# Mamba-like mixer between two expert layers: expert results added in memory by the scatter

## The chip, the cores and the metric

The kernel runs on one core of a Trainium2 chip. The time is device time in microseconds (us). Before the change it is 1339.58 us, the median of 3 runs (1339.52 to 1341.41). The core has five engines that run side by side: PE (matrix products), DVE (vector), ACT (scalar functions and copies), POOL (general, issues the indirect DMAs here) and SP (issues the plain DMAs). They wait for each other by semaphores only. The 16 DMA engines serve the queues of all of them.

## The reference

2048 tokens (2 x 1024) of 512 numbers go through three residual layers. The first and the third are expert layers, the second is a state-space mixer, which the change does not touch.

```python
x = x + 0.5 * ffn(layernorm(x), gate_w, expert_w, expert_b)
x = x + mixer(layernorm(x), ...)
x = x + 0.5 * ffn(layernorm(x), gate_w, expert_w, expert_b)

def ffn(x, gate_w, expert_w, expert_b):          # 8 experts, 512 x 512 each
    logits = einsum('td,ed->te', x, gate_w)
    top_w, top_i = top_k(logits, 2)
    top_w = softmax(top_w)
    gates = zeros(T, 8); gates[t, top_i[t]] = top_w[t]
    y = einsum('td,edo->eto', x, expert_w) + expert_b[:, None, :]
    return einsum('te,eto->to', gates, y)
```

So each token needs two of the eight experts: 4096 (token, expert) pairs.

## The kernel before

The tokens' residual `xres` stays in SBUF, as 16 tiles of 128 tokens. An expert stage has four parts.

1. Normalization. The normalized rows are stored to memory (`xn_rows`, 2048 rows of 512) and transposed for the logits.
2. Routing (`choose`, `route`). DVE finds the two best experts of each token and sorts the 4096 pairs by expert into slots. Each expert's slots are rounded up to whole tiles of 128, so there are at most `MAX_SLOT_TILES` = 39 slot tiles, and all 39 are run. `table` holds the token of each slot, `place` the row to which the slot's result goes, `emap` the expert of each tile. In the first stage DVE also makes the low parts of the weights (`w_lo`), 8 instructions, the last five behind the routing; the products wait for all of them.
3. The loop over 39 slot tiles, three in flight (`U` = 3 buffers, u = 0, 1, 2). POOL gathers 128 rows of `xn_rows` into `xg` (L615); PE transposes them (L530); ACT casts them to a high part (`xg_T_hi`, L592); DVE makes the low part (L753); PE multiplies, 12 products with the high and low parts of the expert's weights (L541); DVE adds the expert's bias into `y_sb` (L762); POOL scatters `y_sb` to `pair_rows` in memory (L609). First choices go to rows 0 to 2047, second choices to rows 2048 to 4095, empty slots to rows behind. Each pair has a row of its own, so no scatter depends on another.
4. Pick-up. SP waits for all scatters and reads the 8 MB of pair rows back (`pick_up`, L444), in eight DMAs. DVE adds each pair, times its gate, to `xres` (`combine`, L784), 32 instructions. In the last stage SP stores `xres` to the output as DVE gets done (L481).

Each engine runs its instructions in the order in which they are written; nothing is reordered. POOL issues gather n and then scatter n - 5. DVE does the low part of tile n + 1 and then result n. PE does the transposition of tile n + 1 and then the products of tile n. ACT has only the casts in the loop.

Beside the first loop SP stores the split weights to memory (16 MB, `keep_experts`, L436), since the mixer needs the room. For the last stage POOL reads them back (`fetch_expert`, L430), four experts before the loop and four between its first gathers. Indirect DMAs and these fetches share POOL's queue.

## Time and profile before

| | before |
|---|---|
| median of 3 runs | 1339.58 us |
| profiled execution, and its span | 1342.69 us, 1340.7 us |
| PE busy | 1128.1 us (84%) |
| DVE busy | 1011.1 us (75%) |
| ACT busy | 544.9 us (41%) |
| POOL busy | 332.9 us (25%) |
| loop of the first stage (first product to end of the last) | 87.3 to 226.1 us |
| loop of the last stage | 1168.4 to 1300.8 us |
| bytes moved by DMA | 209.15 MB |

The span is the time on the core from the first to the last instruction; what the profiled execution takes over it lies around the span. A loop is read from the PE's instructions of line L541. "Idle before" tells what an engine waited for; the name is that of the one that came last. A DMA's landing is counted from the start of the instruction that issues it.

### The profile page before, as it was taken

The page shows a single profiled execution, that of the slowest core. Times are in us where ns is not written, and L with a number is a line of the kernel's source. Part 1 is how long each engine was busy: PE and PEld are TensorE (multiplying, and loading weights), DVE is VectorE, ACT ScalarE, POOL GpSimd, SP SyncE. Part 2 cuts the span into 40 slices and gives each one's busy share as a digit, 9 for nine tenths or more (in the row PEclk, how much of TensorE's full clock was granted, in tenths as well). Part 3 has the DMA queues.
Part 4 walks back from the last instruction along what each step waited for, and adds up shares of the span by engine and source line. Part 5 has one row for each costly group of instructions (what it writes and reads, how often), then busy time and mean ns, then how long its engine had stood idle before and what let it go on. Part 6 is the DMA issues. An engine that isn't in the chain of part 4 may idle for free.

```text
span 1340.7 us, 26540 instructions
## 1 busy us (share of the span) xinstructions
PE 1128.1 (84%) x7827; PEld 906.5 (68%) x7828; DVE 1011.1 (75%) x1620; ACT 544.9 (41%) x1248; POOL 332.9 (25%) x284
## 2 busy tenths in 40 slices
PE   5758997078768999999999999999999997499980
PEld 5636786056647787778777777777787784378860
DVE  6663333898868999998998999999989997533436
ACT  2501111036844655454645555545555455111110
POOL 1034563071001121212112112111121122256640
PEclk9999999588979999999999999999999998699995
DMA  9559654613466342433333433334324325885439
GB/s 356 212 211 409 218 163 134 227 42 110 159 204 153 84 131 80 114 88 113 104 97 94 120 92 97 104 107 110 88 93 122 85 75 193 312 318 164 164 119 374
DMA packets 111936, 209.15 MB, mean 156 GB/s; under 512 B 13710, under 2 KB 40954, under 8 KB 107542
## 3 DMA queue, kind: packets, MB, share of 16 engines
q1 hardware_dynamic: 96832, 150.86, 36.0%
q0 software_dynamic: 14784, 57.68, 12.3%
q8 instruction: 21, 0.34, 0.1%
q14 instruction: 21, 0.17, 0.0%
q10 hardware_dynamic: 278, 0.10, 0.0%
HBM read 145.67 MB, written 62.91 MB: 156 GB/s over the span
## 4 chain that ended last, share of the span: by engine, by line
PE 39%; DVE 24%; issue 9%; DMA 4%; ACT 2%; DVEq 1%; POOL 1%; SPq 0%; ACTq 0%; POOLq 0%
PE bank L1199 10%; PE bank L1105 10%; PE bank L541 7%; DVE x_c L1403 6%; PE bank L1132 3%; DVE x_c L1486 2%; DVE wts L1425 2%; DVE xres L1477 2%; PE bank L1117 2%; PE bank L1068 2%; DVE xres L784 2%; PE bank L1162 1%; PE bank L530 1%; DVE state L1467 1%; DMA pair_rows<-mix_y_sb,mix_place 1%
## 5 line engine op out<-in xcount | busy, mean ns | idle before, releaser
L1105 PE MATMUL bank<-xn_hi,w_hi 128*128 128x512 f32 x512 | 207.7, 406 | 12.8 <-DVE w_lo L1385 12.8
L1105 PE MATMUL bank<-xn_lo,w_hi 128*128 128x512 f32 x512 | 200.8, 392 | 0.0
L1105 PE MATMUL bank<-xn_hi,w_lo 128*128 128x512 f32 x512 | 200.8, 392 | 0.0
L762 DVE TENSOR_TENSOR mix_y_sb<-bank,mix_eb 128x512 f32<-128x512 f32 x78 | 54.0, 692 | 175.2 <-issue 93.4
L1199 PE MATMUL bank<-wo_hi,y_both 128*128 128x512 f32 x512 | 168.5, 400 | 2.2 <-DVE y_both L1399 1.2
L1425 DVE TENSOR_TENSOR_SCAN wts<-a_flat,ident 128x512 f32<-128x512 f32 x128 | 162.1, 1267 | 3.8 <-DMA a_flat<-a_rows 3.8
L1541 POOL TENSOR_TENSOR rs_grp<-v_grp,minus_half 128x4 f32<-128x4 f32 x32 | 69.3, 2167 | 349.2 <-DVE v_grp L1454 349.2
L592 ACT CAST mix_xg_T_hi<-bank 128x512 fp32r<-128x512 f32 x78 | 45.7, 586 | 261.7 <-PE bank L530 261.7
L1403 DVE SCALAR_TENSOR_TENSOR x_c<-x_raw,par,x_c 128x512 f32<-128x512 f32 x192 | 143.4, 761 | 10.7 <-DVE x_c L1403 0.9
L1535 POOL TENSOR_TENSOR c_ring<-c_ring,e_ring 128x512 f32<-128x512 f32 x32 | 56.8, 1775 | 321.8 <-DVE state L1467 164.1
L1105 PEld LDWEIGHTS bank<-xn_hi,w_hi 128*128 128x128 f32 x512 | 96.8, 189 | 38.1 <-DVE w_lo L1385 13.2
L615 POOL DMA_INDIRECT mix_xg<-xn_rows,mix_table x78 | 78.4, 1005 | 148.4 <-DVE mix_place L737 73.0
L1199 PEld LDWEIGHTS bank<-wo_hi,y_both 128*128 128x128 f32 x512 | 97.5, 190 | 23.4 <-DVE y_both L1399 1.6
L1105 PEld LDWEIGHTS bank<-xn_hi,w_lo 128*128 128x128 f32 x512 | 96.7, 189 | 20.8
L1327 ACT ACTIVATE x_tok<-bank,dt_tok 128x64 f32<-128x64 f32 x512 | 108.3, 365 | 5.0 <-PE bank L1117 3.4
L1105 PEld LDWEIGHTS bank<-xn_lo,w_hi 128*128 128x128 f32 x512 | 97.0, 189 | 18.4
L541 PE MATMUL bank<-mix_w_all,mix_xg_T_hi 128*128 x312 | 103.3, 413 | 3.3 <-DVE mix_y_sb L762 2.1
L1199 PE MATMUL bank<-wo_lo,y_both 128*128 128x512 f32 x256 | 100.6, 393 | 0.0
L1477 DVE SCALAR_TENSOR_TENSOR xres<-bank,rs_grp,xres 128x512 f32<-128x512 f32 x128 | 89.7, 742 | 9.7 <-POOL rs_grp L1541 9.7
L609 POOL DMA_INDIRECT pair_rows<-mix_y_sb,mix_place x78 | 77.2, 989 | 64.1 <-DVE mix_y_sb L762 55.9
L1448 DVE TENSOR_TENSOR wts<-wts,g_in 128x1024 f32<-128x1024 f32 x64 | 78.2, 1222 | 5.5 <-DVE b_dec L1437 4.6
L541 PE MATMUL bank<-mix_w_hi,mix_xg_T_hi 128*128 x156 | 65.5, 420 | 10.7 <-issue 10.7
(267 smaller groups left out, 2177.5 us busy)
## 6 DMA issues: line engine op xcount, KB each, us to landing
a_flat<-a_rows SPq DMA_DIRECT2D x128, 256.0 KB, 3.7
w_raw<-in_L_attn_W_in_dram SPq DMA_DIRECT2D x36, 256.0 KB, 3.8
mix_w_raw<-in_L_ffn_expert_w_dram SPq DMA_DIRECT2D x8, 1024.0 KB, 11.8
xn_rows<-mix_xn SPq DMA_DIRECT2D x8, 1024.0 KB, 9.1
w_parts_hi<-mix_w_hi SPq DMA_DIRECT2D x8, 1024.0 KB
w_parts_lo<-mix_w_lo SPq DMA_DIRECT2D x8, 1024.0 KB
mix_w_raw<-pair_rows SPq DMA_DIRECT2D x8, 1024.0 KB, 12.7
g_rows<-g_stage SPq DMA_DIRECT2D x16, 512.0 KB, 3.0
```

The costliest lines, as they stand in the source:

```text
L541: last = nc.tensor.matmul(out_banks[u][:], m.xg_T[px][:, u, k, :], m.weights(pw, e, k), start=(k == 0 and n == 0), stop=(k == KD - 1 and n ...
L609: nc.gpsimd.indirect_dma_start(pair_rows[:, :], bass.IndirectOffsetOnAxis(m.place[:, n:n + 1], 0), m.y_sb[:, n % U, :], None).then_inc(m.y ...
L615: nc.gpsimd.indirect_dma_start(m.xg[:, n % U, :], None, xn_rows[:, :], bass.IndirectOffsetOnAxis(m.table[:, n:n + 1], 0)).then_inc(m.xg_in ...
L1105: last = nc.tensor.matmul(banks[i % 2][:], w_grp[pw][:, i, k, :], xn[px][:, k, b.tb * BLK:(b.tb + 1) * BLK], start=(k == 0 and n == 0), st ...
L1199: last = nc.tensor.matmul(out_bank(b, i)[:], y_part[py][:, j, i * P:(i + 1) * P], wo[pw][:, j, :], start=(j == 0 and n == 0), stop=(j == C ...
L1327: last = nc.scalar.activation(x_tok[:, c, h * HD:(h + 1) * HD], half_banks[c // 2][:, first:first + HD], ACT.Copy, scale=dt_tok[:, ds(b.gr ...
L1403: ins = nc.vector.scalar_tensor_tensor(dst, src[:, k:k + BLK], w[k], dst, ALU.mult, ALU.add)
L1425: nc.vector.tensor_tensor_scan(wts[:, c, :], a_rep[:, c, :], ident4[:], 0.0, ALU.mult, ALU.add).then_inc(scan_done, 1)
L1448: nc.vector.tensor_tensor(w, w, g, ALU.mult).then_inc(wts_ready, 1)
L1477: nc.vector.scalar_tensor_tensor(row, out_bank(b, i)[:], rs_grp[:, b.par, i:i + 1], row, ALU.mult, ALU.add).then_inc(out_added, 1)
L1535: nc.gpsimd.tensor_tensor(c_ring[:, b.par, :], c_ring[:, b.par, :], e_ring[:, b.par, :], ALU.mult).then_inc(cdec_made, 1)
L1541: nc.gpsimd.tensor_tensor(rs_grp[:, b.par, :], v_grp[:], minus_half[:, 0:QT], ALU.pow).then_inc(rs_ready, 1)
```

## The change

The scatter adds in memory. Two tensors `sum_rows0` and `sum_rows1` (2048 rows, and 384 spare rows behind them) take the place of `pair_rows`. SP first stores `xres` there (`begin_sum`), and also writes something into the spare rows. Each scatter then adds its 128 rows to the tokens' rows. Empty slots go to the spare rows, 128 for each of the three buffers.

The result has to be scaled by its gate before it is added, so the gate must come with the slot. Each row of `xn_rows` grows by 16 numbers (`TAIL`): the two gates of the token and zeros, 64 bytes, stored by SP (`store_tail`) once the routing has them. The gather brings 528 numbers a row. DVE picks the first or second gate (`slot_gate`), and ACT scales `y_sb` by it (`scale`).

A token's two experts add to one row. Adding scatters to the same row must not overlap, so ACT waits ahead of scaling (`earlier_experts`) until the scatters of the two tiles before have landed: always for tiles 1, 2 and 3 (and partly 4), and later where the tile begins an expert (`first_i` is 16 there and 0 elsewhere). The third tile before has landed anyway, since it had the same buffer.

The gather now waits for the low part of the tile three before (`xg_ready`), since DVE reads the gate out of `xg`. At the end of the first stage SP reads the sums straight into `xres` (`read_back`), 4 MB. At the end of the last one a single DMA copies the sums to the output.

```diff
+TAIL = 16
+ROW = D + TAIL
...
-        out_rows = out.rearrange("b l d -> (b l) d").rearrange("(t p) d -> p t d", p=P)
-        xn_rows = nc.dram_tensor("xn_rows", [TOKENS, D], F32)
-        pair_rows = nc.dram_tensor("pair_rows", [2 * TOKENS + MAX_SLOT_TILES * P, D], F32)
+        xn_rows = nc.dram_tensor("xn_rows", [TOKENS, ROW], F32)
+        sum_rows = [nc.dram_tensor(f"sum_rows{n}", [TOKENS + U * P, D], F32) for n in range(2)]
+        sums = [rows[:, :] for rows in sum_rows]
...
-        def pick_up(sp, m):
+        def all_added(engine, m):
             for u in range(U):
-                sp.wait_ge(m.y_out[u], m.y_out_before + 16 * SLOT_LOOPS)
+                engine.wait_ge(m.y_out[u], m.y_out_before + 16 * SLOT_LOOPS)
+
+        def store_tail(sp, m):
+            sp.wait_ge(m.gate_exp, m.at(2, 2))
+            sp.dma_start(xn_rows[:, D:ROW].rearrange("(t p) c -> p t c", p=P), m.gate_tail[:]).then_inc(tail_stored, 16)
+
+        def read_back(sp, m):
+            all_added(sp, m)
             for q in range(NQ):
-                for j in range(2):
-                    first = j * TOKENS + q * BLK
-                    sp.dma_start(m.y_pick[:, j, q * QT:(q + 1) * QT, :], pair_rows[first:first + BLK, :].rearrange("(t p) d -> p t d", p=P)
-                                 ).then_inc(m.y_in[q], 16)
+                sp.dma_start(xres[:, q * QT:(q + 1) * QT, :], m.sums[q * BLK:(q + 1) * BLK, :].rearrange("(t p) d -> p t d", p=P)
+                             ).then_inc(m.y_in[q], 16)
+
+        def begin_sum(sp, m, q):
+            sp.dma_start(m.sums[q * BLK:(q + 1) * BLK, :].rearrange("(t p) d -> p t d", p=P), xres[:, q * QT:(q + 1) * QT, :]
+                         ).then_inc(sums_begun, 16)
...
+            store_tail(sp, m)
+            for q in range(NQ):
+                begin_sum(sp, m, q)
+            for n in range(2):
+                for u in range(U):
+                    first = TOKENS + u * P
+                    sp.dma_start(sum_rows[n][first:first + P, :], xres[:, u, :]).then_inc(sums_begun, 16)
             keep_experts(sp, m)
-            pick_up(sp, m)
+            read_back(sp, m)
...
+            sp.wait_ge(out_added, (BLOCKS - 1) * QT)
+            for q in range(NQ - 1):
+                begin_sum(sp, m, q)
...
+            begin_sum(sp, m, NQ - 1)
+            store_tail(sp, m)
...
-            pick_up(sp, m)
-            ends = [QT, 2 * QT, 3 * QT] + list(range(3 * QT + 1, NT + 1))
-            for a, e in zip([0] + ends, ends):
-                sp.wait_ge(m.picked, e)
-                sp.dma_start(out_rows[:, a:e, :], xres[:, a:e, :]).then_inc(all_stored, 16)
-            sp.wait_ge(all_stored, 16 * len(ends))
+            all_added(sp, m)
+            sp.dma_start(out.rearrange("b l d -> (b l) d"), m.sums[0:TOKENS, :]).then_inc(sums_begun, 16)
+            sp.wait_ge(sums_begun, 240)
...
-            with act.Fori(0, SLOT_LOOPS) as i:
+
+            def high(i, u):
+                act.wait_ge(m.turned, m.at(SLOT_STEPS, U + i * U + u + 1))
+                act.wait_ge(m.product_done, m.at(SLOT_STEPS, i * U + u + 1))
+                nc.scalar.copy(m.xg_T[HI][:, u, :, :].rearrange("p k t -> p (k t)"), turn_banks[u][:]).then_inc(m.xg_hi, 1)
+
+            def scale(i, u):
+                act.wait_ge(m.y_ready, m.at(SLOT_STEPS, U + i * U + u + 1))
+                nc.scalar.activation(m.y_sb[:, u, :], m.y_sb[:, u, :], ACT.Copy, scale=m.slot_gate[:, u:u + 1]).then_inc(m.y_scaled, 1)
+
+            def earlier_experts(i, u):
+                later = None
+                for d in range(1, U):
+                    v, turns = (u - d) % U, i + (u - d) // U
+                    if isinstance(turns, int) and turns < 0:
+                        continue
+                    if isinstance(turns, int) and turns == 0:
+                        act.wait_ge(m.y_out[v], m.y_out_before + 16)
+                        continue
+                    if later is None:
+                        later = act.value_load(m.first_i[0:1, ds(i * U + u, 1)], min_val=0, max_val=16)
+                    act.wait_ge(m.y_out[v], later + (turns * 16 + m.y_out_before))
+
+            high(0, 0)
+            high(0, 1)
+            act.wait_ge(m.table_ready, m.at(2, 2))
+            for i in range(2):
                 for u in range(U):
-                    act.wait_ge(m.turned, m.at(SLOT_STEPS, U + i * U + u + 1))
-                    act.wait_ge(m.product_done, m.at(SLOT_STEPS, i * U + u + 1))
-                    nc.scalar.copy(m.xg_T[HI][:, u, :, :].rearrange("p k t -> p (k t)"), turn_banks[u][:]).then_inc(m.xg_hi, 1)
+                    high(i + (u + 2) // U, (u + 2) % U)
+                    earlier_experts(i, u)
+                    scale(i, u)
+            with act.Fori(2, SLOT_LOOPS - 1) as i:
+                for u in range(U):
+                    high(i + (u + 2) // U, (u + 2) % U)
+                    earlier_experts(i, u)
+                    scale(i, u)
+            n = SLOT_LOOPS - 1
+            for u in range(U):
+                if u + 2 < U:
+                    high(n, u + 2)
+                earlier_experts(n, u)
+                scale(n, u)
...
-                pool.wait_ge(m.y_ready, m.at(SLOT_STEPS, U + n + 1))
-                nc.gpsimd.indirect_dma_start(pair_rows[:, :], bass.IndirectOffsetOnAxis(m.place[:, n:n + 1], 0), m.y_sb[:, n % U, :], None
-                                             ).then_inc(m.y_out[n % U], 16)
+                pool.wait_ge(m.y_scaled, m.at(MAX_SLOT_TILES, n + 1))
+                if n == 0:
+                    pool.wait_ge(sums_begun, 160 if m is mixes[0] else 160 + 64)
+                nc.gpsimd.indirect_dma_start(m.sums, bass.IndirectOffsetOnAxis(m.place[:, n:n + 1], 0), m.y_sb[:, n % U, :], None,
+                                             compute_op=ALU.add).then_inc(m.y_out[n % U], 16)
 
             pool.wait_ge(m.table_ready, m.at(2, 1))
+            pool.wait_ge(tail_stored, 16 if m is mixes[0] else 32)
             for n in range(MAX_SLOT_TILES):
-                pool.wait_ge(m.turned, m.at(SLOT_STEPS, n + 1))
+                pool.wait_ge(m.xg_ready, m.at(SLOT_STEPS, n + 1))
...
+            dve.wait_ge(m.gate_exp, m.at(2, 1))
+            st.did(nc.vector.tensor_scalar(m.gate_e[:, 2, :], m.gate_e[:, 1, :], 1.0, None, ALU.add))
...
+            nc.vector.tensor_scalar(m.gate_tail[:, :, 0], m.gate_e[:, 0, :], 0.5, None, ALU.mult)
+            nc.vector.scalar_tensor_tensor(m.gate_tail[:, :, 1], m.gate_e[:, 0, :], 0.5, m.gate_e[:, 1, :], ALU.mult, ALU.mult
+                                           ).then_inc(m.gate_exp, 1)
...
+            st.did(nc.vector.tensor_scalar(m.not_second[:], chosen[1], 0.0, None, ALU.is_ge))
+            st.did(nc.vector.tensor_tensor(m.first_f[:, 1:], m.emap[:, 1:], m.emap[:, 0:MAX_SLOT_TILES - 1], ALU.not_equal))
...
-            nc.vector.tensor_tensor(m.place[:], m.taken[:, 1, :], m.taken[:, 2, :], ALU.add).then_inc(m.table_ready, 1)
-            dve.wait_ge(m.gate_exp, m.at(1, 1))
-            st.then(nc.vector.tensor_scalar(m.gate_e[:, 2, :], m.gate_e[:, 1, :], 1.0, None, ALU.add))
-            st.then(nc.vector.reciprocal(m.gate_e[:, 0, :], m.gate_e[:, 2, :]))
-            st.did(nc.vector.tensor_scalar(m.gates[:, 0, :], m.gate_e[:, 0, :], 0.5, None, ALU.mult))
-            st.did(nc.vector.scalar_tensor_tensor(m.gates[:, 1, :], m.gate_e[:, 0, :], 0.5, m.gate_e[:, 1, :], ALU.mult, ALU.mult))
+            nc.vector.tensor_scalar(m.first_i[:, 1:], m.first_f[:, 1:], 16.0, None, ALU.mult)
+            st.then(nc.vector.scalar_tensor_tensor(m.taken[:, 2, :], m.taken[:, 0, :], 0.0, spare_row[:], ALU.is_equal, ALU.mult))
+            nc.vector.scalar_tensor_tensor(m.place[:], m.taken[:, 0, :], float(TOKENS), m.taken[:, 2, :], ALU.add, ALU.add).then_inc(m.table_ready, 1)
+            dve.wait_ge(m.table_ready, m.at(2, 2))
...
+                nc.vector.scalar_tensor_tensor(m.slot_gate[:, u:u + 1], m.xg[:, u, D + 1:D + 2], m.not_second[:, ds(i * U + u, 1)],
+                                               m.xg[:, u, D:D + 1], ALU.add, ALU.min)
...
-        def combine(dve, st, m, q):
-
-            dve.wait_ge(m.y_in[q], m.y_in_before + 32)
-            for j in range(2):
-                for t in range(q * QT, (q + 1) * QT):
-                    ins = nc.vector.scalar_tensor_tensor(xres[:, t, :], m.y_pick[:, j, t, :], m.gates[:, j, t:t + 1], xres[:, t, :],
-                                                         ALU.mult, ALU.add)
-                    if j == 0:
-                        st.did(ins)
-                    else:
-                        ins.then_inc(m.picked, 1)
-                if j == 0:
-                    st.wait()
...
-                combine(dve, st, m, q)
-                dve.wait_ge(m.picked, (q + 1) * QT)
+                dve.wait_ge(m.y_in[q], 16)
...
-            for q in range(NQ):
-                combine(dve, st, mx, q)
```

ACT in the first stage, from the exponential of the gates (`gate_e`) on. `xg_T_hi` is written by the cast of a tile, `y_sb` by the scaling. Before:

```order
L587 ACTIVATE mix1_gate_e<-mix1_gate_e 128x16 [waits mix_best_ready]
L588 UNCONDITIONAL_BRANCH
L588 ISA
L591 REGISTER_ALU [waits mix_turned]
L592 CAST mix1_xg_T_hi<-bank0 128x512 [waits mix_product_done]
L590 REGISTER_ALU
L591 REGISTER_ALU [waits mix_turned]
L592 CAST mix1_xg_T_hi<-bank1 128x512 [waits mix_product_done]
L590 REGISTER_ALU
L591 REGISTER_ALU [waits mix_turned]
```

After:

```order
L609 ACTIVATE mix1_gate_e<-mix1_gate_e 128x16 [waits mix_best_ready]
L614 CAST mix1_xg_T_hi<-bank0 128x512 [waits mix_product_done,mix_turned]
L614 CAST mix1_xg_T_hi<-bank1 128x512 [waits mix_product_done,mix_turned]
L614 CAST mix1_xg_T_hi<-bank7 128x512 [waits mix_product_done,mix_turned,mix_table_ready]
L618 ACTIVATE mix1_y_sb<-mix1_y_sb,mix1_slot_gate 128x512 [waits mix_y_ready]
L614 CAST mix1_xg_T_hi<-bank0 128x512 [waits mix_product_done,mix_turned]
L618 ACTIVATE mix1_y_sb<-mix1_y_sb,mix1_slot_gate 128x512 [waits mix_y_ready,y_out0]
L614 CAST mix1_xg_T_hi<-bank1 128x512 [waits mix_product_done,mix_turned]
L618 ACTIVATE mix1_y_sb<-mix1_y_sb,mix1_slot_gate 128x512 [waits mix_y_ready,y_out0,y_out1]
L614 CAST mix1_xg_T_hi<-bank7 128x512 [waits mix_product_done,mix_turned]
L618 ACTIVATE mix1_y_sb<-mix1_y_sb,mix1_slot_gate 128x512 [waits mix_y_ready,y_out1,y_out2]
L614 CAST mix1_xg_T_hi<-bank0 128x512 [waits mix_product_done,mix_turned]
```

Ahead of each cast of tile 3 and later there is now the scaling of the tile three before, with its waits for scatters (`y_out0` to `y_out2`, one for each buffer).

POOL in the first stage, from the first gather on. Before:

```order
L615 DMA mix1_xg<-xn_rows,mix1_table 128x512 [waits mix_table_ready,mix_turned,mix_xn_stored1,mix_xn_stored0]
L615 DMA mix1_xg<-xn_rows,mix1_table 128x512 [waits mix_turned] x3
L615 DMA mix1_xg<-xn_rows,mix1_table 128x512 [waits mix_turned,mix_table_ready]
L615 DMA mix1_xg<-xn_rows,mix1_table 128x512 [waits mix_turned]
L609 DMA pair_rows<-mix1_y_sb,mix1_place 9088x512 [waits mix_y_ready]
L615 DMA mix1_xg<-xn_rows,mix1_table 128x512 [waits mix_turned]
```

After:

```order
L677 DMA mix1_xg<-xn_rows,mix1_table 128x528 [waits tail_stored,mix_table_ready,mix_xg_ready,mix_xn_stored1,mix_xn_stored0]
L677 DMA mix1_xg<-xn_rows,mix1_table 128x528 [waits mix_xg_ready] x3
L677 DMA mix1_xg<-xn_rows,mix1_table 128x528 [waits mix_xg_ready,mix_table_ready]
L677 DMA mix1_xg<-xn_rows,mix1_table 128x528 [waits mix_xg_ready]
L670 DMA sum_rows0<-mix1_y_sb,mix1_place 2432x512 [waits sums_begun,mix_y_scaled]
L677 DMA mix1_xg<-xn_rows,mix1_table 128x528 [waits mix_xg_ready]
```

The order is the same; the first gather waits for the tails as well, each gather for a low part (`mix_xg_ready`), each scatter for a scaling (`mix_y_scaled`), and the first one for the start of the sums.

DVE in the first routing, from the ranks on. Before:

```order
L695 TENSOR_TENSOR mix1_rank<-bank3,mix1_bounds 128x128 [waits dve_step]
L698 TENSOR_TENSOR mix1_one_hot<-mix1_one_hot,mix1_rank 128x128 [waits dve_step]
L698 TENSOR_TENSOR mix1_one_hot<-mix1_one_hot,mix1_rank 128x128
L701 TENSOR_REDUCE mix1_slot_f<-mix1_one_hot 128x16 [waits dve_step]
L701 TENSOR_REDUCE mix1_slot_f<-mix1_one_hot 128x16
L703 CAST mix1_slot_i<-mix1_slot_f 128x32 [waits dve_step]
```

After:

```order
L758 TENSOR_TENSOR mix1_rank<-bank3,mix1_bounds 128x128 [waits dve_step]
L761 TENSOR_SCALAR mix1_gate_e<-mix1_gate_e 128x16 [waits mix_gate_exp,dve_step]
L763 TENSOR_TENSOR mix1_one_hot<-mix1_one_hot,mix1_rank 128x128 x2
L765 RECIPROCAL mix1_gate_e<-mix1_gate_e 128x16 [waits dve_step]
L767 TENSOR_REDUCE mix1_slot_f<-mix1_one_hot 128x16 x2
L769 CAST mix1_slot_i<-mix1_slot_f 128x32 [waits dve_step]
```

The first gate instruction now stands ahead of the one-hot products and waits for ACT's exponential (`mix_gate_exp`).

## Rows read from the trace of the kernel before

**Rows 1.** Stretches: length, busy time (count) of each engine, PEclk, DMA share, GB/s.
```profile
57.00:87.00 30.00, 7.79 (x48) 5.55 (x48) 27.05 (x60) 5.84 (x6) 6.55 (x4) 1.00 0.36 124
...
88.00:148.00 60.00, 50.07 (x230) 39.11 (x229) 17.57 (x28) 8.20 (x14) 26.64 (x28) 1.00 0.96 382
...
1136.00:1156.00 20.00, 8.82 (x71) 5.06 (x63) 14.39 (x72) 7.45 (x14) 0.00 (x0) 0.82 1.06 414
...
1200.00:1300.00 100.00, 99.95 (x495) 82.24 (x494) 39.52 (x62) 17.60 (x30) 57.19 (x59) 1.00 0.47 155
```

**Rows 2.** Timeline, one tile of the second loop: start, length, what; idle before it.
```profile
1262.79 0.59 ACT L592 CAST mix_xg_T_hi<-bank 128x512 fp32r<-128x512 f32 x1 [2.64 <-PE bank L530]
...
1263.10 0.69 DVE L762 TENSOR_TENSOR mix_y_sb<-bank,mix_eb 128x512 f32<-128x512 f32 x1 [1.93 <-PE bank L541]
...
1263.71 0.68 DVE L753 TENSOR_TENSOR mix_xg_T_lo<-bank,mix_xg_T_hi 128x512 fp32r<-128x512 f32 x1
...
1264.23 0.99 POOL L609 DMA_INDIRECT pair_rows<-mix_y_sb,mix_place  x1 [0.30 <-issue]
...
1265.98 0.59 ACT L592 CAST mix_xg_T_hi<-bank 128x512 fp32r<-128x512 f32 x1 [2.60 <-PE bank L530]
```

**Rows 3.** DMA issues, 1200 to 1260 us: count, median us to landing.
```profile
pair_rows<-mix_y_sb,mix_place POOLq DMA_INDIRECT x19, 2.9
...
mix_xg<-xn_rows,mix_table POOLq DMA_INDIRECT x19, 3.4
```

**Rows 4.** DMA issues, 110 to 130 us.
```profile
pair_rows<-mix_y_sb,mix_place POOLq DMA_INDIRECT x5, 10.6
```

**Rows 5.** Timeline, end of the first stage.
```profile
225.70 0.39 PE L541 MATMUL bank<-mix_w_hi,mix_xg_T_lo 128*128 x1
...
230.63 12.56 SPq L444 DMA_DIRECT2D mix_w_raw<-pair_rows  x8
...
238.61 5.51 DVE L784 SCALAR_TENSOR_TENSOR xres<-mix_w_raw,mix_gates,xres 128x512 f32<-128x512 f32 x8 [11.06 <-DMA mix_w_raw<-pair_rows]
...
267.92 2.47 DVE L913 BATCH_NORM_STATS2 tile_stats<-xres 128x6 f32<-128x512 f32 x4
```

**Rows 6.** Timeline, end of the second loop and of the kernel.
```profile
1297.75 0.73 PE L541 MATMUL bank<-mix_w_all,mix_xg_T_hi 128*128 x2
...
1305.58 12.75 SPq L444 DMA_DIRECT2D mix_y_pick<-pair_rows  x8
```

**Rows 7.** DMA issues of the whole run.
```profile
b_dec<-in_L_attn_W_in_dram SPq DMA_DIRECT2D x1, 64.0 KB, 2.0
```

**Rows 8.** Timeline, first routing.
```profile
52.16 9.62 ACT L570 CAST mix_w_hi<-mix_w_raw 128x512 fp32r<-128x512 f32 x6
...
59.19 0.49 DVE L698 TENSOR_TENSOR mix_one_hot<-mix_one_hot,mix_rank 128x128 f32<-128x128 f32 x2
...
61.68 0.21 ACT L587 ACTIVATE mix_gate_e<-mix_gate_e 128x16 f32<-128x16 f32 x1
```

**Rows 9.** DMA issues, 94.5 to 96 us.
```profile
pair_rows<-mix_y_sb,mix_place POOLq DMA_INDIRECT x1, 9.0
```

**Rows 10.** Timeline of POOL, start of the first loop.
```profile
87.28 0.94 POOL L615 DMA_INDIRECT mix_xg<-xn_rows,mix_table  x1 [8.20 <-PE bank L530]
...
95.03 1.01 POOL L609 DMA_INDIRECT pair_rows<-mix_y_sb,mix_place  x1 [1.41 <-DVE mix_y_sb L762]
```

**Rows 11.** Timeline, first loop while the weights are stored.
```profile
122.74 0.68 DVE L753 TENSOR_TENSOR mix_xg_T_lo<-bank,mix_xg_T_hi 128x512 fp32r<-128x512 f32 x1
...
125.18 0.49 PE L541 MATMUL bank<-mix_w_hi,mix_xg_T_hi 128*128 x1 [0.94 <-issue]
```

**Rows 12.** Timeline, start of the second loop.
```profile
1161.14 1.07 POOL L615 DMA_INDIRECT mix_xg<-xn_rows,mix_table  x1 [27.20 <-DVE mix_place L737]
...
1175.51 1.02 POOL L609 DMA_INDIRECT pair_rows<-mix_y_sb,mix_place  x1 [0.30 <-issue]
```

**Rows 13.** DMA issues, 1165 to 1185 us.
```profile
pair_rows<-mix_y_sb,mix_place POOLq DMA_INDIRECT x3, 8.6
```

37 lines of the change are left out of this document (20 added, 17 removed).

## The prediction

> **What bounds the kernel now.** I read the table of stretches first, then the timeline of one tile, then the landings of the DMAs, then both ends of an expert stage. There are two expert stages; each runs a loop over 39 slot tiles, and each ends with a read of the pair rows and a sum on DVE.
>
> In the quiet part of a loop PE is busy 99.95 of 100 us and the 16 DMA engines 0.47 [rows 1]. One tile takes 3.19 us (ACT's cast starts at 1262.79 and the next at 1265.98 [rows 2]), and PE fills it. A scatter there lands 2.9 us after its issue [rows 3]. It is different while the split weights are stored beside the first loop: DMA share 0.96, PE busy 50.07 of 60 us [rows 1], and a scatter lands only after 10.6 us [rows 4]. Nothing waits for that landing before, except the reuse of its buffer three tiles later.
>
> After the last product of stage one (225.70 + 0.39 = 226.09) it takes 4.5 us until SP issues the pair reads at 230.63. DVE starts its sums at 238.61 and ends the last statistics at 270.39 [rows 5]. PE has nothing to do in it. In stage two the reads start at 1305.58 and the span ends at 1340.7 [rows 6]: 35.1 us, of which DVE's 32 sums are the larger part. These two ends are what the change removes. What it adds lies in the two loops, where PE is the bound.
>
> **The change part by part.**
> *End of stage one.* 8 MB of reads and 32 sums go; 4.19 MB are read, straight into xres, and 16 statistics stay. The first pair of 1 MB blocks took 238.61 - 230.63 = 8.0 us, so 2.8 us of latency and 2.6 per MB. Now 2.8 + 4 x 2.6 = 13.0 us, and 2.47 us for the last four statistics [rows 5]: 15.5 instead of 270.39 - 230.63 = 39.8. Gain 24.3 us.
>
> *End of stage two.* 35.1 us become one copy from memory to memory of 4.19 MB. No row shows such a copy. Where reads of memory (fetched weights, bias) and writes (normalized rows) run together, the total is 414 GB/s at a share of 1.06 [rows 1]. If the copy counts once, it takes 10.2 us; if each byte counts as a read and as a write, 20.4. I take 20.4, since that row is a mixture of reads and writes and yet moves no more for its share than the stores of the first loop (382 at 0.96). With 2.0 us of latency (a 64 KB DMA lands in that [rows 7]) this is 22.4 us. Gain 12.7; it would be 22.9 at the other bound.
> The Trainium skill (DMA: Bandwidth & Descriptors, section Latency and other measured facts) tells of copies between HBM tensors at 214 GB/s per direction, where other transfers reach twice that; by it the copy takes 19.6 us, and the sum would be 0.8 us lower. The rows of before have no such copy to confirm it.
>
> *Landing of an adding scatter.* It has to read the target row, add and write. Bounds: 2.9 us as the plain one [rows 3], or a gather and a scatter one behind the other, 3.4 + 2.9 = 6.3 (3.4 is the gather's median in the same group). I take 4.4: 0.8 us for moving 256 KB once more (half the DMA share, 0.47 x 3.19 us, for one of a tile's two transfers [rows 1]), and 0.7 for the round trip of the read, an estimate that lies nearer to the lower row.
> Both ends of a stage start behind the last scatter and the new scaling (0.6 us on ACT, as its 512-wide cast of 0.59 [rows 2]), so each loses 0.7 + 1.5 = 2.2 us. Ends together: -24.3 + 2.2 - 12.7 + 2.2 = -32.6 us.
>
> *Start of loop one.* The gates are now computed in the routing, so DVE waits for ACT's exponential. ACT gets to it only behind six weight casts: it ends at 61.89, where DVE wanted to go on at 59.19 [rows 8]. DVE works without a gap from there to the last split weight, which starts the products: +2.7 us. The gathers now wait for the low part instead of the transposition, about 1.4 us later, and are wanted three tiles later: nothing. The start of the sums (5.8 MB from SP) falls into the stretch from 57 to 87 us with a DMA share of 0.36 [rows 1]: nothing; uncovered it would be 14 us.
>
> *Serial scatters in loop one.* This is the largest new cost. ACT scales tile n and then casts tile n+3. Before it scales it waits for the scatters of the two tiles before: without condition for tiles 1, 2 and 3, and otherwise where the expert changes. Counting the drawn tokens, stage one has 36 filled tiles and changes at tiles 4, 9, 14, 18, 23, 27, 31 and 36; stage two at 5, 10 and the same from 14 on. So in stage one scale(1) to scale(4) each wait for the scatter just before, while the weights are stored.
> Scatter 0 was issued at 95.03; now at +2.7, +0.6 for the scaling and +1.3 for gather 5, which goes ahead of it on POOL: 99.6. It landed after 9.0 us [rows 9], although its own queue was nearly empty: POOL had stood idle for 8.20 us ahead of the gather at 87.28, and issued one more gather up to 95.03 [rows 10]. One turn is 9.0 + 0.6 for the scaling + 0.3 for POOL = 9.9 us, and scale(4) ends at 99.6 + 3 x 9.9 + 9.0 + 0.6 = 138.9. Behind it come the cast of tile 7 (0.6), its low part (0.7) and PE's start 1.8 us after that (125.18 - 123.42 [rows 11]): product 7 starts at 142.1. With 32 tiles at 3.19 the loop ends at 244.2 instead of 226.1: +18.1, the 2.7 included. The weights are stored by then, so the slow pace of before (14 tiles in 60 us, 4.3 each [rows 1]) is given back in part.
>
> *Later changes of expert, seven in each stage.* Let R be the start of result n. Before, the scatter of a tile is issued 1.13 us behind its result (1263.10, 1264.23); now gather n+5 waits for the low part that ends at R + 1.29, so the scatter comes at about R + 2.65 [rows 2]. With a landing L, scale(n) ends at R + L + 0.2, counting the 3.19 to the next result; ACT's next cast was due at R + 2.9 and could be 0.4 later, as DVE takes it up behind a result. PE has 0.1 to spare. Loss L - 3.2 = 1.2 us at 4.4, 0 at 2.9, 3.1 at 6.3. Seven in each stage: 2 x 8.4 = 16.8.
>
> *Loop two.* The gather waits for the tail of the rows: 2048 pieces of 64 bytes, stored behind the bias and 1 MB of sum. The DMA is full until 1156 [rows 1], so +2.6 for that MB and 2 to 4 for the tail (512 pieces land in 2.0 [rows 7]): first gather at 1163.3 instead of 1161.14 [rows 12], +2.2. Scatter 0 goes from 1175.51 to 1179.2 (2.2, 0.6 and one gather less the wait it had). Scales 1 to 3 wait each; the landing there is 8.6 at first [rows 13] and L at the end, 5 on the average, so scale(3) ends at 1179.2 + 3 x 5.9 = 1196.9 and product 6 starts 3.2 later, 1200.1. Before it started at 1297.75 - 32 x 3.19 = 1195.7 [rows 6]. +4.4, with bounds of +2.2 and +15.
>
> *Sum.* -32.6 + 18.1 + 16.8 + 4.4 = **+6.7 us**. The profiled execution took 1342.7 (span 1340.7 and 2.0 around it), which is 3.1 over the median of the runs, 1339.6. So 1349.4 for a profiled one and 1346.3 as a median.
>
> **The rivals.**
> *The copy moves at full rate.* For it: stores alone give 382 GB/s at a share of 0.96, so the engines and not the memory may set that number, and an engine may read and write at once. Against: the mixed row is no higher. 10.2 instead of 20.4: 1336.1.
> *The adding scatter lands like a plain one.* For it: the DMA engines are half idle there (0.47), and a landing of 2.9 us is mostly latency. Against: it needs a read before the write. Changes of expert then cost nothing (-16.8), loop two loses 2.2 less, the ends 1.5 less each: 1324.3. This is the clear case of faster.
> *The adding scatter is heavy.* For it: twice the traffic in pieces of 2 KB, and its reads wait for the weights' writes. At L = 5.4 each of 14 changes costs 1.0 more, the seven serial waits 1.0 more, the ends 2 more: 1369; at 6.3 about 1390. It decides from L = 3.2 on, where the next cast is late.
> *The chain of scatters in loop one is short*, since they no longer stand in their own queue: at 6 us a turn product 7 starts 15.6 us earlier, of which some 4 are lost again as more tiles run at the slow pace: 1334.6. Against it the 9.0 us of scatter 0, whose queue was short already.
>
> **How the numbers follow.** Forecast 0.42 (1337 to 1358, for copies and landings between the values taken), full-rate copy 0.19, light scatter 0.11, heavy scatter 0.20, short chain 0.08. A tenth at each end left out, the range is 1322 to 1374. This kernel's measurement tells 0.2% (2.7 us) from no change. Faster: light scatter, short chain, six in ten of the full-rate copies and a little of the heavy-traffic mixtures that cancel: 0.32. Same: 0.15. Slower: 0.53.
>
> **What would show it.** In the profile after: ACT's scale of tiles 1 to 4 about 10 us apart from 98 to 139 us, PE idle between; the wait on ACT ended by DMA of the sum rows; loop one ending near 252 (244.2 and 8.4); xres complete 13 us after its first read; the last copy 22 us long; scatters landing at 4.4 in the quiet part. The forecast is wrong if the scales in the first 50 us of loop one follow each other in under 7 us, if ACT waits at no change of expert, or if the copy takes about 12 us.

## The result, and the profile after

The changed kernel takes 1387.49 us (median of 4 runs, 1381.87 to 1388.27), beside 1340.49 us for the kernel before on the same chip (4 runs, 1339.52 to 1342.94): a ratio of 1.034, 95% interval 1.031 to 1.037. It is slower, as forecast, but by 3.4% and not by 0.5%; the time lies 13 us above the range.

The 45.6 us between the two profiled spans (1386.3 and 1340.7) split at four rows of each kernel: the last result of a loop, SP's first DMA of the mixer, the last result of the second loop, the end. From the timelines of DVE and SP, before:

```profile
226.86 0.69 DVE L762 TENSOR_TENSOR mix_y_sb<-bank,mix_eb 128x512 f32<-128x512 f32 x1 [1.77 <-PE bank L541]
...
272.37 0.37 SPq L1818 DMA_DIRECT2D b_dec<-in_L_attn_W_in_dram  x1
...
1301.81 0.69 DVE L762 TENSOR_TENSOR mix_y_sb<-bank,mix_eb 128x512 f32<-128x512 f32 x1 [2.65 <-issue]
```

The same of the kernel after, with the read of the sums and the last copy:

```profile
269.62 0.69 DVE L831 TENSOR_TENSOR mix_y_sb<-bank,mix_eb 128x512 f32<-128x512 f32 x1 [2.10 <-PE bank L563]
...
276.82 2.54 SPq L453 DMA_DIRECT2D xres<-sum_rows  x4
...
282.59 2.48 DVE L966 BATCH_NORM_STATS2 tile_stats<-xres 128x6 f32<-128x512 f32 x4 [12.28 <-DMA xres<-sum_rows]
...
287.98 5.09 DVE L966 BATCH_NORM_STATS2 tile_stats<-xres 128x6 f32<-128x512 f32 x8 [0.25 <-DMA xres<-sum_rows]
...
295.05 0.37 SPq L1872 DMA_DIRECT2D b_dec<-in_L_attn_W_in_dram  x1
...
1363.04 0.69 DVE L831 TENSOR_TENSOR mix_y_sb<-bank,mix_eb 128x512 f32<-128x512 f32 x1 [2.40 <-PE bank L563]
...
1370.77 0.61 SPq L503 DMA_DIRECT2D out_dram<-sum_rows  x1
```

| part | forecast | measured |
|---|---|---|
| to the last result of loop one | +26.5 | +42.8 |
| end of stage one | -22.1 | -20.1 |
| mixer and loop two | +12.8 | +38.5 |
| end of stage two | -10.5 | -15.6 |
| sum | +6.7 | +45.6 |

The third part begins at SP's first DMA of the mixer (`b_dec`); the forecast takes the mixer as unchanged. The mixer itself, from SP's first DMA to the second routing's scan, takes 874.0 us (874.5 before).

So both ends came out about as worked out, together 3 us better. The two loops lost 81 us instead of 39. Where ACT stands in them is told by two groups of the page of the kernel after (busy us, mean ns, then idle before and what ended it). Before there was no scale, and POOL issued a scatter in 0.99 us ([rows 2]):

```profile
L670 POOL DMA_INDIRECT sum_rows<-mix_y_sb,mix_place x78 | 123.6, 1585 | 115.2 <-ACT mix_y_sb L618 103.3
...
L618 ACT ACTIVATE mix_y_sb<-mix_y_sb,mix_slot_gate 128x512 f32<-128x512 f32 x78 | 56.4, 723 | 160.7 <-DMA sum_rows<-mix_y_sb,mix_place 135.4
```

In these groups ACT waits 135.4 us for landings. The landings themselves, from 150 to 270 us, where the weights are stored already (medians; 2.9 and 3.4 before, [rows 3]):

```profile
sum_rows<-mix_y_sb,mix_place POOLq DMA_INDIRECT x31, 5.1
mix_xg<-xn_rows,mix_table POOLq DMA_INDIRECT x27, 4.4
```

**The start of loop one.** ACT's scales of tiles 0 to 4, in ACT's timeline:

```profile
98.69 0.72 ACT L618 ACTIVATE mix_y_sb<-mix_y_sb,mix_slot_gate 128x512 f32<-128x512 f32 x1 [1.64 <-DVE mix_y_sb L831]
...
111.90 0.72 ACT L618 ACTIVATE mix_y_sb<-mix_y_sb,mix_slot_gate 128x512 f32<-128x512 f32 x1 [11.65 <-DMA sum_rows<-mix_y_sb,mix_place]
...
123.41 0.72 ACT L618 ACTIVATE mix_y_sb<-mix_y_sb,mix_slot_gate 128x512 f32<-128x512 f32 x1 [10.32 <-DMA sum_rows<-mix_y_sb,mix_place]
...
134.75 0.72 ACT L618 ACTIVATE mix_y_sb<-mix_y_sb,mix_slot_gate 128x512 f32<-128x512 f32 x1 [10.15 <-DMA sum_rows<-mix_y_sb,mix_place]
...
140.75 0.72 ACT L618 ACTIVATE mix_y_sb<-mix_y_sb,mix_slot_gate 128x512 f32<-128x512 f32 x1 [4.81 <-DMA sum_rows<-mix_y_sb,mix_place]
```

They are the chain that was forecast, with turns of 13.2, 11.5 and 11.3 us instead of 9.9. The fourth takes 6.0 only: its scatter goes out at 135.75 and lands after 5.0, and SP's stores of the weights end at about 137. So product 7 starts at 143.8 (142.1 was forecast).

**One change of expert**, at tile 10 of stage two, from the timelines of four engines:

```profile
1247.41 0.69 DVE L831 TENSOR_TENSOR mix_y_sb<-bank,mix_eb 128x512 f32<-128x512 f32 x1 [1.91 <-PE bank L563]
...
1248.13 0.73 ACT L618 ACTIVATE mix_y_sb<-mix_y_sb,mix_slot_gate 128x512 f32<-128x512 f32 x1 [0.56 <-DVE mix_y_sb L831]
...
1249.10 0.99 POOL L677 DMA_INDIRECT mix_xg<-xn_rows,mix_table  x1 [0.46 <-DVE mix_xg_T_lo L822]
...
1250.39 1.59 POOL L670 DMA_INDIRECT sum_rows<-mix_y_sb,mix_place  x1 [0.31 <-issue]
...
1255.90 0.72 ACT L618 ACTIVATE mix_y_sb<-mix_y_sb,mix_slot_gate 128x512 f32<-128x512 f32 x1 [5.12 <-DMA sum_rows<-mix_y_sb,mix_place]
...
1256.53 0.57 ACT L614 CAST mix_xg_T_hi<-bank 128x512 fp32r<-128x512 f32 x1
...
1257.46 0.68 DVE L822 TENSOR_TENSOR mix_xg_T_lo<-bank,mix_xg_T_hi 128x512 fp32r<-128x512 f32 x1
...
1259.13 0.72 PE L563 MATMUL bank<-mix_w_all,mix_xg_T_hi 128*128 x2 [2.01 <-DVE mix_xg_T_lo L822]
...
1259.98 1.05 PE L563 MATMUL bank<-mix_w_all,mix_xg_T_hi 128*128 x2
...
1263.92 0.48 PE L563 MATMUL bank<-mix_w_all,mix_xg_T_hi 128*128 x1
```

Result 9 starts at 1247.41, its scatter is issued at +2.98 and lands 5.3 later. Only then does ACT scale tile 10, and behind it cast tile 13, for which PE stands 2.01 us. After that gap pairs of matmuls take 1.05 us instead of 0.62. The table of stretches has the granted clock in the column before the last two (share of full speed):

```profile
1252.00:1257.00 5.00, 4.71 (x25) 3.60 (x23) 0.90 (x2) 1.10 (x3) 1.09 (x2) 1.00 0.72 134
1259.10:1262.50 3.40, 3.37 (x9) 2.67 (x10) 0.72 (x2) 0.72 (x1) 2.79 (x3) 0.61 0.93 155
1263.60:1268.00 4.40, 4.40 (x25) 3.72 (x24) 1.65 (x4) 1.84 (x3) 2.67 (x3) 1.00 0.86 155
```

PE had been at full clock, stood for 2 us and came back at 0.61 of it in the mean, with most of the matmuls at the 1.2 GHz level (0.63 us for one instead of 0.39). The product took 4.44 us (1259.13 to 1263.57) instead of 3.2.

The low clock does not follow every such gap. From result 7 of stage one and result 9 of stage two on, PE stands before one product at each of six changes: 1.4 to 2.8 us each, 13.3 us in all in stage one and 12.3 in stage two. Most of the product behind is at the low clock after three gaps in stage one (2.60, 2.40 and 1.95 us) and four in stage two (2.01, 1.89, 2.04 and 1.89), and at full clock after the others (1.42, 2.84 and 2.07; 2.10 and 2.36). The seventh change, at tile 36, costs PE nothing in either stage: tiles 36 to 38 are the last, so no cast stands behind that scale, and results 34 to 38 take 12.8 us, 3.2 a tile.

### The profile page after: what moved, and what is told of

It is laid out like the page before. It is cut to its first block, busy times and chain, and to the rows that moved or that the text cites. A ratio compares the mean times of both kernels' runs of the same rounds, so it can differ in the third digit from the quotient of the medians.

```text
span 1386.3 us, 27134 instructions
## 1 busy us (share of the span) xinstructions
PE 1158.5 (84%) x7827; PEld 924.0 (67%) x7828; DVE 976.4 (70%) x1638; ACT 596.6 (43%) x1327; POOL 372.3 (27%) x284
## 4 chain that ended last, share of the span: by engine, by line
PE 35%; DVE 19%; issue 9%; DMA 8%; ACT 3%; POOL 1%; DVEq 1%; ACTq 0%; SPq 0%; POOLq 0%
PE bank L1158 11%; PE bank L1252 10%; DVE x_c L1456 5%; DMA sum_rows<-mix_y_sb,mix_place 5%; PE bank L1185 3%; PE bank L563 2%; DVE x_c L1539 2%; DVE wts L1478 2%; PE bank L1121 2%; PE bank L1215 2%; DVE xres L1530 2%; PE bank L1170 2%; DVE wo_lo L1445 1%; DMA xn_rows<-mix_gate_tail 1%; POOL mix_xg L677 1%
## 5 line engine op out<-in xcount | busy, mean ns | idle before, releaser
L1158 PE MATMUL bank<-xn_hi,w_hi 128*128 128x512 f32 x512 | 207.5, 405 | 12.8 <-DVE w_lo L1438 12.8
L1478 DVE TENSOR_TENSOR_SCAN wts<-a_flat,ident 128x512 f32<-128x512 f32 x128 | 158.9, 1242 | 3.8 <-DMA a_flat<-a_rows 3.8
L670 POOL DMA_INDIRECT sum_rows<-mix_y_sb,mix_place x78 | 123.6, 1585 | 115.2 <-ACT mix_y_sb L618 103.3
L1594 POOL TENSOR_TENSOR rs_grp<-v_grp,minus_half 128x4 f32<-128x4 f32 x32 | 58.9, 1839 | 338.8 <-DVE v_grp L1507 338.8
L563 PE MATMUL bank<-mix_w_all,mix_xg_T_hi 128*128 x312 | 111.3, 441 | 25.5 <-issue 12.5
L618 ACT ACTIVATE mix_y_sb<-mix_y_sb,mix_slot_gate 128x512 f32<-128x512 f32 x78 | 56.4, 723 | 160.7 <-DMA sum_rows<-mix_y_sb,mix_place 135.4
L1158 PEld LDWEIGHTS bank<-xn_hi,w_hi 128*128 128x128 f32 x512 | 96.8, 189 | 38.1 <-DVE w_lo L1438 13.3
L1158 PEld LDWEIGHTS bank<-xn_hi,w_lo 128*128 128x128 f32 x512 | 96.7, 189 | 20.5
L1252 PE MATMUL bank<-wo_lo,y_both 128*128 128x512 f32 x256 | 100.6, 393 | 0.0
L563 PE MATMUL bank<-mix_w_hi,mix_xg_T_hi 128*128 x156 | 70.3, 451 | 35.7 <-issue 16.3
```

Source lines behind the costliest of these rows:

```text
L563: last = nc.tensor.matmul(out_banks[u][:], m.xg_T[px][:, u, k, :], m.weights(pw, e, k), start=(k == 0 and n == 0), stop=(k == KD - 1 and n ...
L618: nc.scalar.activation(m.y_sb[:, u, :], m.y_sb[:, u, :], ACT.Copy, scale=m.slot_gate[:, u:u + 1]).then_inc(m.y_scaled, 1)
L670: nc.gpsimd.indirect_dma_start(m.sums, bass.IndirectOffsetOnAxis(m.place[:, n:n + 1], 0), m.y_sb[:, n % U, :], None, compute_op=ALU.add).t ...
L1158: last = nc.tensor.matmul(banks[i % 2][:], w_grp[pw][:, i, k, :], xn[px][:, k, b.tb * BLK:(b.tb + 1) * BLK], start=(k == 0 and n == 0), st ...
L1252: last = nc.tensor.matmul(out_bank(b, i)[:], y_part[py][:, j, i * P:(i + 1) * P], wo[pw][:, j, :], start=(j == 0 and n == 0), stop=(j == C ...
L1478: nc.vector.tensor_tensor_scan(wts[:, c, :], a_rep[:, c, :], ident4[:], 0.0, ALU.mult, ALU.add).then_inc(scan_done, 1)
```

## The experiments

All ran beside the kernel before. Each ratio is to before, with its 95% interval. There were two theories at first. A: the waits on ACT cost it. B: the adding scatter itself does. The cuts of code are shortened to what matters.

**no_waits, no_change_waits, no_first_waits, no_waits_plain.** The slots of an expert are in the order of its tokens. The last tiles of one expert therefore hold late tokens and the first tiles of the next early ones. Worked out from the inputs, no tile shares a token with either of the two tiles before it, in either stage; the third before it is waited for in any case, as its buffer is used again. So the waits can be left out here with the same sums. no_waits_plain also leaves out the addition: its scatter overwrites the rows, so its output is not the reference's, and it serves for the time alone.

```diff
@@ no_waits
-                    earlier_experts(i, u)
                     scale(i, u)
@@ no_waits_plain, on top
-                m.y_sb[:, n % U, :], None, compute_op=ALU.add)
+                m.y_sb[:, n % U, :], None)
@@ no_change_waits: only the constant waits of earlier_experts stay (tiles 1 to 3, and tile 4 for tile 2)
-                    if later is None:
-                        later = act.value_load(m.first_i[0:1, ds(i * U + u, 1)], ...)
-                    act.wait_ge(m.y_out[v], later + (turns * 16 + m.y_out_before))
@@ no_first_waits: the constant ones go, but for tile 4
+                        if i * U + u == 4:
                             act.wait_ge(m.y_out[v], m.y_out_before + 16)
```

no_waits: 

> The changed kernel without any of ACT's waits for earlier experts' scatters (the reuse of a buffer three tiles later still waits for its landing). In these data no two neighbouring tiles of different experts share a token, so the sums stay the same. Theory A, the waits on ACT cost it all: both loops run as before the change, each some 3 us late at its start. The last product of stage one comes at about 230 us instead of 268.9, and stage two's loop takes some 36 us less: 1387.5 - 39 - 36 = about 1312 us, faster than before the change. Theory B, the adding scatter itself is the bound (POOL needs 1.59 + 1.02 + 0.6 us a tile, and the landing of 5.1 us holds the buffers): the tile's turn stays well over 3.19 us and the time over 1330.

no_change_waits: 

> The changed kernel with the waits at the changes of expert left out, those of tiles 1, 2, 3 (and of tile 4 for tile 2) kept. Theory A with 3.6 us for each of 14 changes: 14 x 3.6 = 50 less and a little for tile 4 of stage one: 1335 us. If a change cost what I forecast (1.2 us, and 2.1 with the landing as it turned out), it saves 17 to 29 us: 1358 to 1370. Theory B: no gain.

no_first_waits: 

> The changed kernel with only the constant waits of tiles 1, 2 and 3 left out, those at the changes of expert kept. Theory A: in stage one tile 7 comes some 19 us earlier, of which about 5 are lost as more tiles run beside the stores of the weights; in stage two some 8: 1387.5 - 22 = 1365 us. Theory B: no gain.

no_waits_plain: 

> As no_waits, but the scatter overwrites its rows and does not add (part of the sum is left out). Theory A, an adding scatter costs only where something waits for its landing: the loops as in no_waits, only the two ends some 1 to 2 us shorter each: 1309. Theory B: faster than no_waits by 20 us and more, since POOL's issue falls from 1.59 to 1.0 us.

| kernel | median us | ratio |
|---|---|---|
| after | 1387.5 | 1.034 (1.031 to 1.037) |
| no_first_waits | 1373.6 | 1.026 (1.024 to 1.029) |
| no_change_waits | 1348.4 | 1.006 (1.004 to 1.009) |
| no_waits | 1333.0 | 0.995 (0.993 to 0.997) |
| no_waits_plain | 1311.7 | 0.978 (0.976 to 0.980) |

The waits at the changes cost 39.1 us, the constant ones of tiles 1 to 3 another 15.4 (13.9 taken out first). A is right for 54 us. How the loops share it is told by the starts of DVE's results in the profiles:

| | after, us | no_change_waits, us | at PE's 3.19 a tile, us |
|---|---|---|---|
| stage one, result 7 to 38 | 121.8 (147.85 to 269.62) | 105.0 (145.92 to 250.91) | 98.9 |
| stage two, result 9 to 38 | 115.6 (1247.41 to 1363.04) | 98.6 (1226.43 to 1325.07) | 92.5 |

The waits cost 16.8 and 17.0 us there. That is PE's gaps of above (13.3 and 12.3) with about 1.2 us for each product at the low clock (three and four of them). Another 6.1 us over PE's pace stay in each stage without them.

But 1312 was expected without any waits, and 21 us of B were left: the adding scatter costs even where nothing of another expert waits. Stretches of the quiet loop, of no_waits:

```profile
1200.00:1260.00 60.00, 57.37 (x278) 46.17 (x277) 24.78 (x53) 22.71 (x35) 43.23 (x35) 1.00 0.85 151
```

and of no_waits_plain:

```profile
1200.00:1260.00 60.00, 60.00 (x295) 48.98 (x294) 25.98 (x55) 24.08 (x37) 35.46 (x37) 1.00 0.52 165
```

PE is no longer full, and the DMA engines are at 0.85 instead of 0.52 for no more bytes. One turn of no_waits, in the timelines of DVE, ACT and POOL:

```profile
200.21 0.69 DVE L815 TENSOR_TENSOR mix_y_sb<-bank,mix_eb 128x512 f32<-128x512 f32 x1 [1.93 <-issue]
...
200.94 0.72 ACT L618 ACTIVATE mix_y_sb<-mix_y_sb,mix_slot_gate 128x512 f32<-128x512 f32 x1 [0.87 <-DVE mix_y_sb L815]
...
201.90 0.98 POOL L661 DMA_INDIRECT mix_xg<-xn_rows,mix_table  x1 [0.47 <-DVE mix_xg_T_lo L806]
...
203.19 1.59 POOL L654 DMA_INDIRECT sum_rows<-mix_y_sb,mix_place  x1 [0.30 <-issue]
...
210.34 0.69 DVE L815 TENSOR_TENSOR mix_y_sb<-bank,mix_eb 128x512 f32<-128x512 f32 x1 [1.73 <-PE bank L563]
```

This is a ring over the three result buffers: 2.98 us to the scatter's issue, 5.2 to its landing (that kernel's median), 1.9 until DVE writes the buffer again at 210.34. 10.1 us for three tiles are 3.38 a tile, more than PE's 3.19. Before it was 1.1 + 2.9 + 1.9 = 5.9 ([rows 2, 3], and the same 1.9), far from mattering. The row at 210.34 names PE's product as what came last; that it is the landing, and the instruction between it and the result, that sets the turn is what the next kernels test.

**no_waits_load_first, no_waits_scatter_first, plain_scatter, guarded_both.** The first two shorten the ring in one place each. `value_load` reads the expert's number of the tile into a register.

```diff
@@ no_waits_load_first: in result()
+                e = dve.value_load(m.emap_i[0:1, ds(i * U + u, 1)], ...)
                 dve.wait_ge(m.product_done, ...)
                 if not (isinstance(i, int) and i == 0):
                     dve.wait_ge(m.y_out[u], i * 16 + m.y_out_before)
-                e = dve.value_load(m.emap_i[0:1, ds(i * U + u, 1)], ...)
@@ no_waits_scatter_first: in expert_pool
             for n in range(MAX_SLOT_TILES):
+                if n >= U + 2:
+                    scatter(n - U - 2)
                 pool.wait_ge(m.xg_ready, m.at(SLOT_STEPS, n + 1))
                 (gather n)
-                if n >= U + 2:
-                    scatter(n - U - 2)
```

no_waits_load_first: 

> no_waits with DVE's load of the expert's number ahead of its waits for the product and for the landing. Theory D: the 1.9 us from the landing to the result fall to 1 or less, 9.2 / 3 = 3.07 us, so PE is the bound again: 1320 us as with the scatter first. Theory E: 1333.

no_waits_scatter_first: 

> no_waits with POOL's scatter n - 5 issued ahead of gather n instead of behind it. Theory D, the ring of three result buffers sets the turn: 2.98 us from the start of a result to the issue of its scatter, 5.2 to its landing, 1.9 until DVE starts the result three tiles on, 10.1 / 3 = 3.38 us a tile. Without the gather's 1.3 us it is 8.8 / 3 = 2.9, under PE's 3.19: loops at 3.19, PE busy all the time, 1320 us. Theory E, the adding scatter slows the loop through the DMA engines (share 0.87) or POOL: the turn stays 3.38 us and the time at 1333.

Load first: 1318.8 us, 0.985 (0.983 to 0.986), as D had it. Result 9 to 38 of stage two now take 92.7 us (1202.22 to 1294.89), against 98.8 in no_waits. PE is full again, and the DMA engines still stand at 0.92:

```profile
1200.00:1260.00 60.00, 60.00 (x302) 49.60 (x301) 28.19 (x57) 22.29 (x37) 48.23 (x38) 1.00 0.92 166
```

So their load didn't slow the loop, and E falls. Scatter first: 1334.0 us, 0.996 (0.994 to 0.997), no gain, and there D's number failed. The reading of that trace: the gather now goes out 1.9 us later, and the ring of the gathered rows (low part, gather, landing, transposition, cast) is then as long as the one that was shortened. This reading has no run of its own.

plain_scatter is the changed kernel with all waits and without the `compute_op`, so it leaves out the addition too. 

> The changed kernel with all its waits, but the scatter overwrites and does not add (part of the sum is left out). Theory A, the chain of a change is result, scale, gather's issue, scatter's issue and landing, and it costs what it exceeds one turn by, and then TensorE's low clock: with the landing at 3.0 us instead of 5.1 a change costs 0.1 to 0.5 us instead of 3.6, the waits of tiles 1 to 3 some 2 us less each, the ends 4 less in all: about 1333 us. Theory C, it is the blocked ACT queue and not the length of the landing that costs: under 15 us less, over 1370.

It took 1337.2 us (0.999, 0.997 to 1.000; its runs lay from 1331.6 to 1341.3). Theory A said 1333, C over 1370; A is near, C falls. With the plain scatter's landing (3.0 us in no_waits_plain, against 5.1), 50 of the 76 us over no_waits_plain's 1311.7 go, though ACT's queue is blocked at the same places. Beside the stores of the weights its landings stay long: results 3 to 6 are 9.1, 9.2 and 8.7 us apart.

guarded_both: 

> A kernel that is right for all data: ACT waits for a scatter of another expert only where the two tiles could share a token. DVE works that out from the expert's numbers and the first token of each tile (11 small instructions, 2 us), and three small DMAs give the landing semaphores a start above zero, so that tiles 1 to 3 need no constant wait. It has the scatter ahead of the gather and the load ahead of the waits too. In these data no tile waits. Theories A and D: 1320 us plus up to 2 in stage one for the 11 instructions, 1320 to 1322, faster than before the change by 1.4%. If A and D fail: 1333 or more.

It took 1336.2 us (0.998, 0.997 to 0.999), not 1320. It had the scatter ahead of the gather, which gains nothing, and its loop one began 3.9 us later than that of no_waits_scatter_first (first result at 100.6 against 96.7), with the same starting DMAs as overlap_waits below. Its profiled execution was the slowest of ten (1341.6), so the rest of the gap isn't settled by it.

**late_keep and scatter_first**: the two links of the chain that was forecast.

```diff
@@ late_keep: in mix_sync
+            sp.wait_ge(m.y_out[0], m.y_out_before + 32)
             keep_experts(sp, m)
```

late_keep: 

> The changed kernel, but SP starts to store the split weights only when the scatter of tile 3 has landed. Theory F, it is the stores of the weights that make the first scatters land after 10 us: they land after about 5 as in the quiet part, a turn of the chain takes 6.8 us instead of 11.4, and tile 7's result comes 14 us earlier (134 instead of 147.9). The stores then run beside tiles 4 to 12 and take some 8 us of it back: 1380 us. Theory G, an adding scatter at the head of the loop is slow by itself: scatters 0 to 2 still take 9 us and more, no gain, and the later stores cost some us: 1388 or over.

1394.6 us, 1.040 (1.038 to 1.042). The first scales of ACT, with SP's stores held back:

```profile
103.55 0.72 ACT L619 ACTIVATE mix_y_sb<-mix_y_sb,mix_slot_gate 128x512 f32<-128x512 f32 x1 [4.70 <-DMA sum_rows<-mix_y_sb,mix_place]
109.61 0.72 ACT L619 ACTIVATE mix_y_sb<-mix_y_sb,mix_slot_gate 128x512 f32<-128x512 f32 x1 [4.86 <-DMA sum_rows<-mix_y_sb,mix_place]
...
157.26 0.72 ACT L619 ACTIVATE mix_y_sb<-mix_y_sb,mix_slot_gate 128x512 f32<-128x512 f32 x1 [13.10 <-DMA sum_rows<-mix_y_sb,mix_place]
```

A turn takes 6.1 us instead of 11.4, so F is right that the stores make the landings long. They took more back than was expected, so the time failed where the landings held: they then ran beside tiles 5 to 13, and the scale of tile 9, a change of expert, waited 13.1 us for its landing.

scatter_first moves the scatter ahead of the gather, with all waits kept. 

> The changed kernel with all its waits, POOL's scatter n - 5 issued ahead of gather n. Theory A: the gather's 1.3 us leave the chain of each change of expert and of each of the waits of tiles 1 to 3: of 3.6 us a change costs 2.3 or less, 14 x 1.3 = 18 us, and some 5 more from the first waits: about 1364 us. Theory C, the place of the gather doesn't count: 1387.

1387.5 us, 1.035 (1.033 to 1.037): A's number failed. ACT's wait at a change does fall (3.56 us at 1260.42, against 5.12 in the rows above at the same tile 10), but now PE waits for the gathers instead, which in the kernel after it never does between 1240 and 1360 us. The view of PE's transpositions (L552) in that stretch, what their engine stood idle for before them, in us and times:

```profile
  issue: 12.3, 6
  DMA mix_xg<-xn_rows,mix_table: 9.8, 6
```

**overlap_waits and its repairs**: a form built to hold for all inputs. ACT waits only where a tile could share a token with one of the two before.

```diff
@@ route(): one key per tile, 4096 x expert + first token of the tile
+ key[1:40] = emap_i * (4096 / UNIT) + taken[0]; key[0] = key[1]; key[40] = 4096 * 7
+ first_i[n] = 16 * (key[n + 2] - key[n - 1] > 4096)
@@ mix_pool(): a first value over zero for the landing semaphores
+ for u in range(U): pool.dma_start(turn_rows[...], minus_half[...]).then_inc(m.y_out[u], 16)
```

(These two cuts tell in short what the code does. The key is held one place to the right, so key[n + 2] is that of tile n + 1.)

overlap_waits: 

> A kernel right for all data, cheaper than guarded_both: ACT waits for the two scatters before only where the tiles could share a token. DVE finds that with three small instructions on one partition: a key for each tile (4096 times the expert, plus the first token), and a wait where the key of tile n + 1 is over 4096 above that of tile n - 2. Three small DMAs start the landing semaphores above zero. DVE's load of the expert's number stands ahead of its waits; POOL's order is as in the changed kernel. In these data no tile waits. Theory D: as no_waits_load_first, 1318.8, plus 1 us for the instructions in stage one: 1320 us, 1.5% faster than before the change. If the flags or the register loads on ACT cost more than that: 1325 or over.

1339.4 us, 0.999 (0.997 to 1.001). The loops ran as in no_waits_load_first (38 turns in 141.4 us against 142.9). Its profiled execution was the fastest of twelve (1331.2; they go up to 1343.9), 12.5 us over that of no_waits_load_first. The first result came 5.0 us later (100.0 against 95.0), and the mixer took 881.5 us instead of 873.7, which the next kernel takes up. For the further 8 us of the median there is no trace. The late start: the landings of the input, first of no_waits, then of overlap_waits:

```profile
xres<-_attn_hidden_states_dram SPq DMA_DIRECT2D x4, 1024.0 KB, 8.9
```

```profile
xres<-_attn_hidden_states_dram SPq DMA_DIRECT2D x4, 1024.0 KB, 15.7
```

The three starting DMAs, of 128 pieces of 4 bytes each, stood beside them. The next kernel gives them fewer and larger pieces and issues them later.

overlap_small_start: 

> As overlap_waits, but the three DMAs that start the landing semaphores come behind POOL's four rstds and have one piece of 64 bytes each instead of 128 pieces of 4 bytes. In overlap_waits the second MB of the input landed 4.5 us later than without them and everything behind it. Theory D and this reason: 1320 to 1322 us. If the flags or ACT's register loads cost it: over 1330.

1331.6 us, 0.994 (0.992 to 0.995). The start was repaired (first result at 95.9), by the pieces or by the later place; no run tells which. But the mixer took 888.7 us. DVE's scans in it, idle before them in us and times:

```profile
L1483 DVE TENSOR_TENSOR_SCAN wts<-a_flat,ident x128: 1159/1217/2299, 382.5 to 1105.2; 128x512 f32<-128x512 f32 x128
its engine sat idle before it (us, times) until:
  issue: 14.4, 6
```

Six stops, one per turn of the mixer's loop (92 us apart), for nothing that the profile shows; overlap_waits has 12.9 us of the same. Two last runs put 5 and 11 tiny memsets more at the start of DVE's work.

overlap_pad5: 

> overlap_small_start with 5 tiny memsets more on DVE in the first 10 us, ahead of the input's landing. Theory H, the stops of DVE in the mixer's loop hang on how many instructions stand ahead of it (guarded_both has 9 more than this one and no such stop): here or with 11 more they are gone and the time is 1319 to 1322. Theory I, the flags and register waits cause them: 1331 in both.

overlap_pad11: 

> As overlap_pad5 with 11 memsets. Theory H: at least one of the two has no stop in front of the scan, and then a mixer of 874 us and 1319 to 1322 in all. Theory I: 1331.

1321.0 us, 0.985 (0.982 to 0.988), and 1323.5 us, 0.988 (0.984 to 0.992). Neither has such a stop (mixer 874.9 and 877.7 us), though the flags and register waits are the same as before. So theory I falls, and H is borne out: instructions added far ahead of the mixer take the stops away. Whether their number, their place in memory or their time does it is open, and so is whether the transfers of instructions (queue 14 in the traces) have a part in it. overlap_pad5 is 1.5% faster than the kernel before the change. It ran on these inputs alone, where no tile has to wait; that it is right for others rests on how the key is built. In the profile of its last loop, PE is full:

```profile
1200.00:1260.00 60.00, 60.00 (x302) 49.58 (x302) 28.48 (x57) 24.37 (x38) 48.39 (x38) 1.00 0.92 165
```

## Why the prediction was wrong, step by step

- **Ends of the stages: right within some 5 us.** Read and statistics took 16.2 us (15.5 forecast). The copy landed after 15.1 us, not 22.4: the choice of 20.4 us for the bytes was wrong, and the rival of the full rate (10.2, 12.2 with the latency) was nearer. It gave 7 us back; the last scatters, which land later, took 2 of them. The Trainium skill (DMA: Bandwidth & Descriptors, section Latency and other measured facts) gives 214 GB/s per direction for copies between HBM tensors, there in tiles of 128 rows of 16 KB. Here 4.19 MB in 15.1 us with all latency are 278 GB/s, and the measurement decides.
- **Serial scatters in loop one: the mechanism right, the number in part by luck.** Product 7 came at 143.8 instead of 142.1. The turns were forecast too short (9.9 us, against 11.3 and more), but the last one too long (6.0 us measured), and the two nearly cancel.
- **Landing of an adding scatter: 5.1 us, not 4.4.** Inside the bounds, nearer to the gather and scatter in a row (6.3) than was chosen. Over the 14 changes of the sum that is 10 us. With L = 5.1 the prediction's own prices (1.0 us a change, 1.0 a serial wait and 2 at the ends for each us of L) give about 1362 us, still 25 too little.
- **Cost of a change: the step that failed.** The formula L - 3.2, 1.2 us with L = 4.4, counts how late the next cast is and nothing else. For the landing in the rows above (5.3) it gives 2.1 us, and PE's gap is 2.01: the wait itself was understood. But the seven changes from result 7 of stage one on cost 22.9 us in all (121.8 - 98.9), and those from result 9 of stage two on 23.1: 3.3 us each in the mean, or 3.8 for each of the six that PE stands at. Two terms were put at nothing. One is the low clock behind some of the gaps, about 1.2 us each time, three times in stage one and four in stage two; the rows show it, and no run took it out by itself. The other is the ring of result buffers: the 6.1 us of each stage that stay in no_change_waits and are gone in no_waits_load_first (3.20 us a tile from result 9 to 38, in both stages). In the whole kernel without waits that move is worth 14.2 us; no run has it with the waits kept. The scatter had been followed to ACT's wait only, and not to the other wait on the same landing, that of DVE for its buffer. The change moved this ring from 5.9 us to 10.1, and three turns of PE are 9.6.
- **The count of changes.** The prediction takes seven later changes in each stage, but by its own list stage two has eight: tile 5 is one, and its scale waits 7.96 us up to 1234.77. That is one more at its price, 1.2 us. In turn the change at tile 36 costs PE nothing.
- **Start of loop two: 10 us too small.** The first gather came as forecast (+2.0 for +2.2). Then scatters 1 and 4 landed late, as the chain of waits shows (start and length in us; the middle row is scatter 2):

```profile
1208.88 8.02 DMA sum_rows<-mix_y_sb,mix_place
1217.93 4.81 DMA sum_rows<-mix_y_sb,mix_place
...
1227.04 7.71 DMA sum_rows<-mix_y_sb,mix_place
```

Each late one was issued within 6 us behind a fetch of 2 MB of weights on the same queue; that the fetch makes it late is read from this order, and no run takes the fetches away. A turn had been put at 5.9 us in the mean. By result 9 the loop is 16.0 us behind (1247.41 against 1208.71, less the 22.7 by which the mixer starts later), where 5.6 were forecast. In no_waits it is still 6.0 behind (1210.84, with a mixer that starts 3.9 earlier), so 10 of the 16 hang on ACT's waits.
- **The sum of it, beside the table:** 14.5 us too little in the changes of stage one, 14.1 in those of stage two (where the loop before was itself 0.6 us over 3.19 a tile), 1.2 for the eighth change, 10.4 in the start of loop two, 1.8 in the first chain; 3.1 too much at the ends. That makes up the 38.9 us between +6.7 and +45.6. The rival of the heavy scatter, with 1369 at L = 5.4, had the longer landing right, but neither the ring nor the clock.

That waits were to be placed there at all is a rule of the Trainium skill (DMA: Bandwidth & Descriptors, section Rules for kernel authors): an accumulating DMA beside another access of the same bytes can lose an addition. No run here shows such a loss. In these inputs the neighbouring tiles of two experts have no rows in common, and then the wait guards nothing.

## What to carry to other kernels

A landing that gets longer has to be followed to every wait on it: here to the next user of the data, and also to the writer of the same buffer. Write each as a ring (issue, landing, restart, over the number of buffers) and compare it with the turn of the bound engine. Where the bound engine is made to stand for some 2 us, allow for the slow clock behind it as well: here it came after 7 of 12 such gaps, and cost about 1.2 us each time. And before a wait is paid for, look whether the two sides can touch the same rows: the order of the slots had excluded it here, and a test of four small DVE instructions can find it out for any input.

## What the runs showed of the hardware

- An indirect scatter that adds takes POOL 1.59 us to issue and lands after 5.1 us, a plain one 0.99 and 3.0 (no_waits_plain). With it the share of the DMA engines in the loop is 0.85 at 151 GB/s (no_waits) instead of 0.52 at 165 (no_waits_plain), and gathers beside it land in 4.4 us instead of 3.4.
- A register load ahead of DVE's waits instead of behind them was worth 14 us over 78 tiles, in the kernel whose ring of buffers was the bound (1333.0 to 1318.8).
- With three DMAs of 128 pieces of 4 bytes beside them (overlap_waits), four loads of 1 MB had a median landing of 15.7 us instead of 8.9 (no_waits).
- After gaps of 1.4 to 2.8 us PE came back at the 1.2 GHz level in 7 of 12 cases, and at full clock in 5; the length of the gap does not separate them (2.84 us without, 1.89 with).
- In overlap_small_start DVE stood six times for 1.6 to 3.1 us in the mixer's loop, for nothing that the profile shows; with 5 or 11 more memsets at the start of DVE's work it did not.
